# A decoder layer on one NeuronCore: key and query moves handed to SyncE and DMA, GpSimd's powers put first, TensorE's order changed

**Trace summary.** How to read it: one execution, slowest core, us unless ns; L and a number is a source line. 1 busy time by engine, 2 the same in 40 slices (tenths; PEclk the granted TensorE clock), 3 DMA queues, 4 the chain that set the end, 5 groups by cost and what they waited for, 6 DMA issues and landing times.

```text
span 260.0 us, 4100 instructions
## 1 busy us (share of the span) xinstructions
PE 224.7 (86%) x1376; PEld 161.5 (62%) x1383; DVE 195.5 (75%) x590; ACT 118.5 (46%) x210; POOL 101.4 (39%) x125
## 2 busy tenths in 40 slices
PE   7899968877857859999895999998979999899990
PEld 2454746633334537867663678676548997689980
DVE  5299664987979968999996699999986776663114
ACT  2444534978609874114784156449553320013100
POOL 8300053351393572143237513259912073121721
PEclk9999997979979999999999799999999999999997
DMA  5798000000000000500000015000000510006001
GB/s 159 234 353 249 9 20 8 13 1 3 0 0 3 22 0 4 183 0 3 1 19 3 3 24 179 20 4 0 3 0 0 167 59 1 3 1 213 14 0 40
DMA packets 11823, 13.09 MB, mean 50 GB/s; under 512 B 2349, under 2 KB 11034, under 8 KB 11290
## 3 DMA queue, kind: packets, MB, share of 16 engines
q1 hardware_dynamic: 11610, 12.76, 15.7%
q10 hardware_dynamic: 192, 0.07, 0.1%
HBM read 11.18 MB, written 1.09 MB: 47 GB/s over the span
## 4 chain that ended last, share of the span: by engine, by line
PE 56%; DVE 30%; issue 5%; POOL 3%; ACT 3%; ACTq 1%; another core or an unknown queue 1%; POOLq 0%; DVEq 0%
PE MU L1243 12%; PE MG L1243 10%; DVE negm L839 6%; PE SA L1168 4%; PE AV L1202 4%; DVE top L773 3%; PE SA L1256 3%; DVE work L778 3%; PE AV L1085 3%; DVE stats L858 2%; PE MU L1256 2%; DVE pre L894 2%; PE AV L1273 2%; PE MG L1120 2%; PE MU L1120 2%
## 5 line engine op out<-in xcount | busy, mean ns | idle before, releaser
L461 POOL TENSOR_TENSOR wd_hid<-hid,cb 128x256 f32<-128x256 f32 x40 | 28.0, 732 | 52.0 <-DMA cb<-comb_dram 30.5
L594 ACT ACTIVATE wgu_expo_silu<-ST,cexp 128x512 f32<-128x512 f32 x64 | 40.1, 683 | 14.1 <-PE ST L1187 14.0
L839 DVE TENSOR_REDUCE negm<-SA 128x2 f32<-128x512 f32 x64 | 41.0, 681 | 4.4 <-PE SA L1168 2.7
L406 POOL TENSOR_TENSOR qs<-qs,qm 128x512 f32<-128x512 f32 x11 | 14.0, 1273 | 61.2 <-DVE qm L820 60.7
L622 ACT ACTIVATE wgu_expo_silu<-MG 128x512 f32<-128x512 f32 x20 | 12.0, 598 | 42.7 <-PE MG L1243 42.7
L1187 PE MATMUL ST<-qx,kmask 128*128 128x256 bf16 x128 | 24.1, 288 | 8.1 <-ACT wgu_expo_silu L594 6.9
L773 DVE MAX8 top<-work 128x8 f32<-128x256 f32 x72 | 26.7, 412 | 0.0
L918 DVE TENSOR_TENSOR hid<-MU,wgu_expo_silu 128x512 f32<-128x512 f32 x20 | 13.8, 689 | 16.5 <-PE MU L1243 16.1
L437 POOL TENSOR_TENSOR rstd<-vare,halfneg 128x2 f32<-128x2 f32 (+1 forms) x16 | 10.4, 651 | 40.1 <-DVE vare L863 39.8
L778 DVE MATCH_REPLACE8 work<-top,work 128x256 f32<-128x256 f32 x64 | 25.6, 407 | 0.0
L1187 PEld LDWEIGHTS ST<-qx,kmask 128*128 128x128 bf16 x128 | 10.4, 100 | 21.5 <-ACT wgu_expo_silu L594 15.1
(11 more groups left out here) (207 smaller groups left out, 501.7 us busy)
## 6 DMA issues: line engine op xcount, KB each, us to landing
cb<-comb_dram SPq DMA_DIRECT2D x4, 1152.0 KB, 5.7
x_sb<-in_x_dram SPq DMA_DIRECT2D x2, 512.0 KB, 4.8
wgu_expo_silu<-in_L_ffn_w_gate_dram SPq DMA_DIRECT2D x1, 1024.0 KB, 9.5
wgu_expo_silu<-in_L_ffn_w_up_dram SPq DMA_DIRECT2D x1, 1024.0 KB, 8.4
wd_hid<-in_L_ffn_w_down_dram SPq DMA_DIRECT2D x2, 512.0 KB, 6.1
out_dram<-yo SPq DMA_DIRECT2D x8, 128.0 KB, 2.1
wqkv_avT_attn<-in_L_attn_W_qkv_dram SPq DMA_DIRECT2D x1, 512.0 KB, 4.5
kmask<-k SPq DMA_DIRECT2D x28, 16.0 KB, 1.8
```

Source lines behind the costliest of these rows:

```text
L406: pool.tensor_tensor(qs[:, kind, :], qs[:, kind, :], qm[:, kind, :], ALU.add).then_inc(sums_done, 1)
L461: ins = pool.tensor_tensor(hid[:, 2 * f + i, :], hid1[:, n % RING, i, :], cb[:, e, :], ALU.mult)
L594: release(act.activation(expo[:, h % ER, :, :], src[:, :].rearrange("p (t s) -> p t s", t=QT), ACT.Exp, scale=cexp[:, 0:1]), ("st", b, h))
L839: release(dve.tensor_reduce(negm[:, t, h:h + 2], src[:, :].rearrange("p (h s) -> p h s", h=2), AX.X, ALU.max, negate=True), ("s", b, i))
```

**Starting point.**

| | us |
|---|---|
| median of 3 runs | 262.28 (262.22 to 262.37) |
| the profiled execution, own time | 261.79 |
| its span, first to last instruction | 260.0 |
| PE busy | 224.7 (86%) |
| DVE busy | 195.5 (75%) |
| ACT busy | 118.5 (46%) |
| POOL busy | 101.4 (39%) |

**Computes.**

```python
x = layernorm(x + attn(x))              # 16 heads of 16; q, k, v put on an fp8 grid with one
                                        # scale each (max |.| / 448 over all four batches)
x = layernorm(x + adjacency(ctx, x))    # sim = (ctx Wq)(ctx Wk)^T per batch; entries at or above a row's
                                        # 76th largest keep sigmoid(sim); symmetrised; weighed with x
x = layernorm(x + experts(x))           # 8 experts, top 2 by a router, and one shared expert
```

**Modification.**

- SP issues all eight key copies of batch 0; ACT's `move_keys_first` is gone.
- From batch 2 on POOL writes the queries once, into a new tile `q8` (all 128 partitions); SP copies the halves into `qx` and clears the spare rows from a tile of zeros: four DMAs a batch (`move_queries`), for which PE waits in `query_scores`. A DVE memset at the start fills the zeros.
- POOL: both `inv_std` come before `on_grid(b+2, 0)`; in the prologue the bias additions come before `on_grid(1, 2)`.
- PE, prologue: v's `great_transpose` and the matmul with ones come before `similarities` 2 and 3; the first two `query_scores` come before the first `weights_across`; one `query_scores` of batch 1 comes earlier; `maxima_across(1, 1)` goes behind `heads_across(0)` into stage 0.
- PE, token stages: `attend(b+1, 2)` comes before `tokens_across(b)`; HELD is (2, 3).
- ACT and DVE: some steps of the prologue change places; in the stages DVE's `rounders(b+2, 2)` (stage 2: a top-k round) come before `norm2`.

```diff
@@ tiles, plan
+        q8 = sb("q8", [P, KC, S], BF16)
+        zeros = sb("zeros", [P, KC * S], BF16)
+        plan(("sim", 3), "ST0")
-        plan(("sim", 3), "SA1")
...
@@ sync
-            sp.wait_ge(slots_zeroed, 2)
+            sp.wait_ge(slots_zeroed, 3)
...
-            move_keys(0, 0, HG // 2)
+            move_keys(0)
             move_keys(1)
+            def move_queries(b):
+                sp.wait_ge(q_staged, b - 1)
+                full(sp, ("st", b - 2, NH - 1))
+                for u in range(2):
+                    half, rows = slice(HALF * u, HALF * (u + 1)), slice(HALF * (1 - u), HALF * (1 - u) + 4 * PARTS)
+                    sp.dma_start(qx[half, b % 2, u, :, :], q8[half, :, :]).then_inc(q_moved, 16)
+                    sp.dma_start(qx[rows, b % 2, u, :, :], zeros[rows, :].rearrange("p (k s) -> p k s", k=KC)).then_inc(q_moved, 16)
             for b in range(B + 1):
                 if b + 2 < B:
                     move_keys(b + 2)
+                    move_queries(b + 2)
@@ gpsimd, on_grid
-                elif kind == 0:
-                    if b >= 2:
-                        full(pool, ("st", b - 2, NH - 1))
-                        for u in range(2):
-                            row = HALF * (1 - u)
-                            pool.memset(qx[row:row + 4 * PARTS, b % 2, u, :, :], 0.0).then_inc(rows_cleared, 1)
-                            pool.wait_ge(rows_cleared, 2 * (b - 2) + u + 1)
+                elif kind == 0 and b < 2:
...
+                elif kind == 0:
+                    pool.wait_ge(q_moved, 16 * 4 * (b - 2))
+                    pool.tensor_tensor(q8[:, :, :], *(m[:, 0, :].rearrange("p (k s) -> p k s", k=KC) for m in (qs, qm)),
+                                       ALU.subtract).then_inc(q_staged, 1)
@@ gpsimd, order
             on_grid(0, 2)
-            on_grid(1, 2)
...
                 pool.tensor_tensor(x_sb[:, t, :], x_sb[:, t, :], bout[:], ALU.add).then_inc(bias_added, 1)
+            on_grid(1, 2)
...
                 inv_std(0, b + 1)
+                inv_std(1, b + 1)
                 if b + 2 < B:
                     on_grid(b + 2, 0)
-                inv_std(1, b + 1)
-                if b + 2 < B:
                     on_grid(b + 2, 2)
@@ scalar
-            move_keys_first()
             scale_qkv(1, 1)
             context_qk(1)
...
             scale_qkv(1, 0)
-            weights_out(2)
-            weights_out(3)
+            for n in range(2, 5):
+                weights_out(n)
             scale_qkv(0, 2)
-            weigh_sim(0)
-            for n in range(4, NWG):
+            for n in range(5, NWG):
                 weights_out(n)
             maxima_out(0, 0)
-            scale_wout()
             exponentials(0, 0, 6)
             maxima_out(0, 1)
+            weigh_sim(0)
...
             maxima_out(1, 0)
+            scale_wout()
@@ vector
+            dve.memset(zeros[:, :], 0.0).then_inc(slots_zeroed, 1)
...
-            rounders(1, 1)
             src = full(dve, ("mx", 2))
             release(dve.tensor_reduce(gmaxv[:, :], src[0:1, 0:P], AX.X, ALU.max), ("mx", 2))
-            topk_rounds(0, 6, 7)
+            rounders(1, 1)
...
             dve.reciprocal(inv3[:, 2:3], scale3[:, 2:3]).then_inc(scales_done, 1)
-            row_maxima(0, 0, 6)
+            topk_rounds(0, 6, 7)
+            row_maxima(0, 0, 2)
             rounders(1, 0)
-            row_maxima(0, 6, 9)
+            row_maxima(0, 2, 9)
             split_maxima(0, 0)
-            row_maxima(0, 9, 13)
+            row_maxima(0, 9, 10)
             rounders(0, 2)
-            row_maxima(0, 13, NSF)
+            row_maxima(0, 10, NSF)
             split_maxima(0, 1)
-            row_maxima(1, 0, 4)
-            topk_rounds(0, 7, 8)
-            row_maxima(1, 4, 9)
+            row_maxima(1, 0, 9)
             split_maxima(1, 0)
             rounders(1, 2)
+            topk_rounds(0, 7, 8)
...
                 residual2(b)
+                if second:
+                    rounders(b + 2, 2)
+                elif nxt:
+                    topk_rounds(b + 1, cuts[1], cuts[1] + 1)
                 norm2(b)
                 if second:
-                    rounders(b + 2, 2)
-                if nxt:
                     topk_rounds(b + 1, cuts[1], cuts[1] + 1)
@@ tensor, query_scores
-                    pe.wait_ge(quantized[0], 2 * (b + 1))
+                    if b < 2:
+                        pe.wait_ge(quantized[0], 2 * (b + 1))
+                    else:
+                        pe.wait_ge(q_moved, 16 * 4 * (b - 1))
@@ tensor, prologue
             context_qk(1)
+            great_transpose(2, amax3[:, 2:3])
             similarities(2)
-            great_transpose(2, amax3[:, 2:3])
-            similarities(3)
             read_out(pe, ("mx", 2))
...
-            weights_across(0)
-            weights_across(1)
+            similarities(3)
             query_scores(0, 0, 2)
-            for n in range(2, NWG):
+            for n in range(NWG - 2):
                 weights_across(n)
-                query_scores(0, n, n + 1)
+                query_scores(0, n + 2, n + 3)
+            weights_across(NWG - 2)
+            weights_across(NWG - 1)
             maxima_across(0, 0)
...
+            query_scores(1, 0, 1)
             maxima_across(0, 1)
...
+            maxima_across(1, 0)
             attend(0, NG - 1)
-            maxima_across(1, 0)
-            query_scores(1, NWG, NSF)
-            maxima_across(1, 1)
+            query_scores(1, NH - AHEAD + 1, NSF)
@@ tensor, stages
-            HELD = (3, 2)
+            HELD = (2, 3)
...
+                if nxt:
                     maxima_across(b + 1, 1)
...
+                if nxt:
+                    attend(b + 1, 2)
                 tokens_across(b)
-                if nxt:
-                    attend(b + 1, 2)
```

More of the change, by code:

```diff
@@ L223, in decoder_layer @@
                 plan(("s", b, i), ("SA0", "SA1")[i % 2])
-            if b == 1:
-                plan(("mT", 1, 1), "SA0")
         for b in range(B):
-            if 1 < b + 1 < B:
+            if b + 1 < B:
                 plan(("mT", b + 1, 1), "SA0")
@@ L292, in decoder_layer @@
         km_done = [sem(f"kmask_half{u}_written") for u in range(2)]
-        rows_cleared = sem("maxima_rows_cleared")
+        q_staged, q_moved = sem("queries_staged"), sem("queries_moved")
         slots_zeroed, ones_rows = sem("slots_zeroed"), sem("ones_rows_written")
@@ L347, in _, with move_keys @@
                              warm[r:r + PARTS, 0:S].unsqueeze(1).broadcast_to((PARTS, 2 * KC, S))).then_inc(ones_rows, 16)
-            def move_keys(b, first=0, last=HG):
+            def move_keys(b):
                 sp.wait_ge(quantized[1], b + 1)
@@ L353, in move_keys @@
                     full(sp, ("st", b - 2, NH - 1))
-                for hh in range(first, last):
+                for hh in range(HG):
                     sp.dma_start(kmask[HD * hh:HD * (hh + 1), b % 2, hh:NH:HG, :],
                                  k8[HD * hh:HD * (hh + 1), :, :]).then_inc(km_done[hh // 4], 16)
-            move_keys(0, 0, HG // 2)
+            move_keys(0)
             move_keys(1)
+            def move_queries(b):
[5 more added lines that the diff above has]
+                    sp.dma_start(qx[rows, b % 2, u, :, :], zeros[rows, :].rearrange("p (k s) -> p k s", k=KC)).then_inc(q_moved, 16)
             for b in range(B + 1):
@@ L553, in scale_qkv @@
                 if b >= 1:
-                    act.wait_ge(quantized[kind], 2 * b if kind == 0 else b)
+                    if kind == 0:
+                        act.wait_ge(quantized[0], 2 * min(b, 2))
+                        if b == 3:
+                            act.wait_ge(q_staged, 1)
+                    else:
+                        act.wait_ge(quantized[kind], b)
                 src = qkraw[:, kind, :, b * S:(b + 1) * S] if kind < 2 else vraw[:, QT * b:QT * (b + 1), :]
@@ L568, in values_out @@
                 release(act.copy(vraw[:, 2 * n:2 * n + 2, :], src[:, :].rearrange("p (t c) -> p t c", t=2)), ("v", n))
-            def move_keys_first():
-                act.wait_ge(slots_zeroed, 2)
-                act.wait_ge(quantized[1], 1)
-                for hh in range(HG // 2, HG):
-                    act.dma_start(kmask[HD * hh:HD * (hh + 1), 0, hh:NH:HG, :],
-                                  k8[HD * hh:HD * (hh + 1), :, :]).then_inc(km_done[1], 16)
             def maxima_out(b, g):
@@ L1332, in _ @@
                 read_out(pe, ("wt", n))
-            for h in range(NSF - NWG):
+            AHEAD = NSF - NWG
+            for h in range(AHEAD):
                 query_scores(0, NWG + h, NWG + h + 1)
                 key_scores(0, h)
+            query_scores(1, 0, 1)
             maxima_across(0, 1)
-            for h in range(NSF - NWG, NH):
+            for h in range(AHEAD, NH):
                 key_scores(0, h)
-                query_scores(1, h - NSF + NWG, h - NSF + NWG + 1)
```

(12 more changed lines are left out.)

6 lines of the change are left out of this document (4 added, 2 removed).

**Estimate beforehand.** The prediction took PE's waits ahead of the busy second parts as the bound: 261.79 - 4.3 (prologue) - 0.8 (stage 0) - 4.3 (stage 1) = 252.4, plus 0.49 for the median: 252.9 us, range 250 to 257.

**Effect.** New time over old: 0.9668, so faster.

| | before | after |
|---|---|---|
| median, first measurement | 262.32 (262.22 to 263.83) | 254.96 (251.95 to 255.96) |
| ratio | | 0.9668 [0.9575, 0.9761] |
| median, second measurement (another chip) | 263.93 | 254.63 (254.01 to 256.08) |
| ratio | | 0.9668 [0.9628, 0.9708] |
| profiled execution: own time, span, mean clock | 261.79, 260.0, 0.966 | 255.96, 254.1, 0.983 |

What follows compares the result with a forecast made beforehand.

Steps and rivals of the forecast that it cites:

- Bounds of the kernel, and x2's chain: Token stages: second parts pass shifts on whole; gain only where PE waits; x2 2.9 us earlier in stages 0 and 1.
- Prologue, -4.3: Prologue, start and end together: 4.3 us gained, bounds -5.5 and -2.5.
- -2.3 was said of the start: Prologue's start: earlier scaling and first maximum, then a new DVE stall; sixth maximum at 47.5 instead of 49.8.
- -2.3 was said of the end: Prologue's end: from last maximum to heads about 0.4 us in place of 2.7.
- a risk of the change: Prologue rival: DVE's new stall and the lower clock leave only -2.0 there, 255.2 us; chance 0.25.
- Stage 0, -0.8: Stage 0: tokens_across starts earlier, but ACT's copy of x2 lies open; 0.8 us gained, bounds 0 and -1.48.
- Stage 1, -4.3: Stage 1: PE's 2.51 us idle and the clock's fall (1.74) go; 4.3 us gained, bounds -2.5 and -4.9.
- PE never waits: Stage 1, ahead of tokens_across: x2 is there at 139.9 to 140.7, before attend ends at 141.2.
- the second rival: Stage 1: POOL's sum holds norm2, x2 up to 0.8 us after PE wants it; 253.7 us, chance 0.12.
- Queries, 0: Stages 0 and 1: queries by DMA land 1.8 us before PE's first query_scores needs them; cost nothing.
- Stage 2, 0: Stage 2: 1.21 us idle becomes 0.9 plus 0.5 before route; no net change, bounds -0.5 and +0.9.
- Stage 3, 0: Stage 3: route waits for x2's low part as before; no change.

Runs made afterwards that it cites:

- e3: Changed kernel with everything of the token stages undone, only the prologue new: 255.61 us, ratio 0.9715.
- e12: Kernel before with one edit, SP issuing all eight key copies of batch 0 and ACT none: 258.96 us, ratio 0.9845.
- e2: Changed kernel, but POOL begins the queries of batch b+2 only when norm2 has written x2: 254.50 us, ratio 0.9652.
- e9: Changed kernel with the prologue's end put back (batch 1's values ahead of bias additions, maxima_across(1, 1) ahead of heads_across(0)): 256.34 us, ratio 0.9732.
- e6: Kernel before with the edits of the token stages alone, prologue as before: 260.09 us, ratio 0.9867.
- e1: Changed kernel with HELD back at (3, 2): 253.16 us, ratio 0.9594.
- e7: Changed kernel with four of batch 0's key copies issued by ACT again: 259.73 us, ratio 0.9860.
- e8: Changed kernel with attend behind tokens_across again: 255.68 us, ratio 0.9680.
- e5: Changed kernel with HELD at (3, 2) and SP issuing the previous batch's outputs only after cb has landed: 253.48 us, ratio 0.9606.
- e10: Changed kernel with HELD at (3, 2), POOL's sum behind norm2, and outputs behind cb's landing: 252.47 us, ratio 0.9595.

**Why the prediction came out as it did.**

- **Bounds of the kernel, and x2's chain:** right up to stage 1. The wait for x2 went in stage 0 and shrank from 2.51 to 0.64 in stage 1, the power starts 0.1 us behind the variance, and the second parts of stages 0 and 1 pass the shift on. That of stage 2 does not.
- **Prologue, -4.3:** mis-sized. Of the -6.53 at the experts of stage 0, 0.76 are stage 0's own (22.39 us from `heads_across(0)` to the experts, against 23.15 in e3), which leaves -5.8. At the last maximum the changed kernel is 2.85 ahead (it ends at 71.28 for 74.13), where -2.3 was said of the start. From there to the heads it takes 0.34 us for 2.73, -2.4, where -2.3 was said of the end. The last 0.5 goes with the fall at 75 of the kernel before. The steps came out as said (41.4: 40.88; stall 1.3: 1.64; sixth maximum 47.5: about 47.1; `heads_out` 72.5: 71.62). What was left out of the sum is that the kernel before ran at half clock three times in the prologue; the prediction took a fall there for a risk of the change, and it was a cost that went. And by e12 the gain at the first maximum needs no edit but that of ACT's issues.
- **Stage 0, -0.8:** measured -0.76, against e3.
- **Stage 1, -4.3:** measured -3.70. "PE never waits" failed: it waits 0.64, because the second rival's mechanism, POOL's sum holding `norm2`, is real. The step that failed is the reading of L902 as "not of the fast sort" from 0.37 us for 256 columns. Each of its two instructions is held by one of POOL's. By the Trainium skill ("SBUF — State Buffer", Who interferes with whom) a `tensor_scalar` is among the operations that can take the ports shared with GpSimd, and the one that comes second then blocks for the whole instruction; the trace agrees with 2.70 against 0.74, where the prediction had preferred a duration as evidence. Its price at the place was right too (0.7 for up to 0.8), but by e2 it is gone again at x2 of stage 2. Of the clock's share, 1.64, it was right that it goes, wrong that it goes with the wait: e3 and e12 have the wait and no fall.
- **Queries, 0:** no wait for them; that they free DVE's small router steps from POOL was not seen.
- **Stage 2, 0:** the waits are 0.74 and 0.69 for the 0.9 and 0.5 foretold, and without a fall the stage takes 48.98 to 48.99 (e9, e6) for 48.87 before. The fall makes it 50.02: 1.0 us.
- **Stage 3, 0:** this is the step that failed: +3.45. x2's low part is late by HELD (0.43, e1). The fall costs 1.27 (6.45 us from transposes to experts, 5.18 in e6, e7 and e8). The other 1.75 lie ahead of x2: 0.5 is the end of stage 2's fall, and 1.2 is the longer wait for `adj` (1.70 for 0.47), which POOL's products hold when `cb` lands late. Why `cb` lands late stays open: it is late in e3 too (7.8, and a wait of 1.21), with the stages as before, so not all of it is due to the change. On `adj`, whose two inputs lie in SBUF, the same section of the Trainium skill says that such an instruction contends with a GpSimd one that reads SBUF; the trace agrees: 1.83 us ending 0.3 behind POOL, 0.98 before the change, where POOL was nearly done.

Why the clock falls in stages 2 and 3 stays open. With the stages as changed, or all of their edits but one or two, it fell in stage 2 in 6 of 11 profiles and in stage 3 in 5 of 11, with the stages as before in none of 3; but the same wait (0.74 and 0.7) stands ahead of a fall in some and of none in others, and e5 fell in stage 3 behind 0.27. Filling these waits with other work was not tried, nor e10 with e12's order in the prologue, which has no stall at 43.8.

**What to carry to other kernels.**

Look for the lower clock in the kernel before, stretch by stretch, ahead of any sum: a slow stretch can go with a change though the wait ahead of it stays (1.64 us in e3), and it can come to another place. A DMA issue takes time of the engine that issues it; four of them on ACT, 2.2 us just ahead of what PE waited for, were worth 4 to 5 us of the 7.5 that the whole prologue brought by e3's ratio. And an engine that is held costs at the end only where it, or who waits for it, sets the pace there: measure the distance to the next point that both must pass.

**What the runs showed of the hardware that was not expected.**

- `norm2` (0.37 us for 256 columns, scalars from memory) is held by POOL like the rounders: 2.70 us for two. So are a copy of two columns (1.15 us) and a cast of four (0.97, otherwise 0.17).
- A PE wait of 2.5 us in stage 1 was followed by the lower clock in one profile of three (before; not e3, e12). One stretch at the lower clock, in e12, was 10 us long (0.57 on the mean from 70 to 82).
- A broadcast of 1152 KB, 5.7 to 6.0 us from issue to landing by each kernel's median, takes 6.1 to 7.9 in stage 2, where two outputs of 128 KB are issued 1.7 to 2.0 us behind it, and 6.5 and 6.8 where these wait for it.
